# The first attention of a four-layer kernel: tokens and keys by sequences instead of halves, with part of that work inside its loop of heads

### What does this kernel compute?

```python
# B, S, D = 4, 256, 128; four layers of attention and a mixture of experts
x = x + L0_xattn(layernorm(x), ctx, lens, W_q, W_k, W_v, W_o)    # "a0", 8 heads of 16
x = x + L0_ffn(layernorm(x), ...)                                # "f0", top 2 of 8 experts + a shared one
x = x + L1_xattn(layernorm(x), ctx, ctx, ...)                    # "a1"
...
def L0_xattn(queries, keys, lens, W_q, W_k, W_v, W_o):
    Q, K, V = (heads(t @ W.T) for t, W in ((queries, W_q), (keys, W_k), (keys, W_v)))
    scores = einsum('hbqd,hbkd->hbqk', Q, K) / sqrt(16)
    scores = where(arange(256) < lens[:, None], scores, NEG)     # by keys
    attn = softmax(scores) * (arange(256) < lens[:, None])       # by queries
    return merge_heads(einsum('hbqk,hbkd->hbqd', attn, V)) @ W_o.T
```

### What does the change do?

Tokens of the first attention now go in four pieces of 256 (one sequence each), the keys in three (256, 256, 512). The queries of sequences 2 and 3, the second half of the keys, the values, half of the mask row and the query mask move into the steps of the loop of heads. Each of the three parts is written to DRAM once, and the reads repeat it into the rows that use it: one write and three reads per piece and side, where there were three writes and one read per half and side. The query parts stand in `W` instead of `spare`. ScalarE issues the loads of the context and the lengths, the small tables load behind the second piece, and TensorE does 16 turns of a unit matrix first of all.

```diff
-LATER = {2: 14, 3: 21}
+LATER = {"a0": {2: 2, 3: 6}, "a2": {2: 14, 3: 21}, "a3": {2: 14, 3: 21}}
...
-        parts0 = spare[:, :].bitcast(bf16).rearrange("p (c t) -> p c t", c=3)
+        parts0 = W[:, 0:2, :].rearrange("p e c -> p (e c)")[:, 0:1536].bitcast(bf16).rearrange("p (c t) -> p c t", c=3)
...
+        def keys_piece(p):
+
+            return (slice(0, 256), slice(256, 512), slice(512, TOK))[p]
...
-            sp.dma_start(x[:, 0:4, :], x_tiles[:, 0:4, :]).then_inc(sem("ld.x0"), 16)
+            sp.dma_start(x[:, 0:2, :], x_tiles[:, 0:2, :]).then_inc(sem("ld.x0"), 16)
             sp.dma_start(aw[:, 0:2, :], A["aw"][0:2].rearrange("w i o -> i w o")).then_inc(sem("ld.qk"), 16)
-            for c in range(2):
-                sp.dma_start(cT[:, 512 * c:512 * (c + 1)], A["ctxT"][:, 512 * c:512 * (c + 1)]).then_inc(sem(f"ld.ctx{c}"), 16)
+            sp.dma_start(x[:, 2:4, :], x_tiles[:, 2:4, :]).then_inc(sem("ld.x1"), 16)
             sp.dma_start(aw[:, 2:4, :], A["aw"][2:4].rearrange("w i o -> i w o")).then_inc(sem("ld.aw"), 16)
-            sp.dma_start(x[:, 4:8, :], x_tiles[:, 4:8, :]).then_inc(sem("ld.x1"), 16)
-            sp.dma_start(leni[:, :], bass.AP(A["lens"].tensor, 0, [[0, 128], [1, B]])).then_inc(sem("ld.lens"), 16)
...
+            def first_out(side, p):
+
+                cols = keys_piece(p) if side else piece("a0", p)
+                sp.wait_ge(*at("a0", "kp" if side else "qp", p + 1))
+                sp.dma_start(scratch[side, 0:3, :, cols].rearrange("r p t -> p r t"), (parts if side else parts0)[:, :, cols])\
+                  .then_inc(written("a0", side, p)[0], 16)
+
+            def first_in(side, p):
+
+                H, d, _ = NARROW["a0"]
+                cols = keys_piece(p) if side else piece("a0", p)
+                sp.wait_ge(*written("a0", side, p))
+                if side and p == 2:
+                    sp.wait_ge(*keys_landed("a0", 0))
+                by_head = scratch[side].rearrange("r (i h) t -> r i h t", h=H)
+                for first, many, part in RUNS[side]:
+                    dst = (Qs, Ks)[side][d * first:d * (first + many), 0:H, cols]
+                    if part is None or many == 1:
+                        src = scratch[side].rearrange("r (i h) t -> (r i) h t", h=H)[d * (part or 0):d * ((part or 0) + many), :, cols]
+                    else:
+                        src = by_head[part:part + 1, :, :, cols].broadcast_to([many, d, H, cols.stop - cols.start])
+                    sp.dma_start(dst, src).then_inc((keys_landed if side else landed)("a0", p)[0], 16)
...
+            def mask_to_heads(c):
+                sp.wait_ge(sem("c.mask"), c + 1)
+                cols = slice(512 * c, 512 * (c + 1))
+                sp.dma_start(Ks[MASK_ROW:MASK_ROW + 1, 1:8, cols], Ks[MASK_ROW:MASK_ROW + 1, 0:1, cols].broadcast_to([1, 7, 512]))\
+                  .then_inc(keys_landed("a0", 2 * c)[0], 16)
...
-            stack_out("a0", 1, 0)
-            stack_out("a0", 0, 0)
-            stack_in("a0", 1, 0)
-            stack_in("a0", 0, 0)
-            sp.wait_ge(sem("c.mask"), 1)
-            sp.dma_start(Ks[MASK_ROW:MASK_ROW + 1, 1:8, :], Ks[MASK_ROW:MASK_ROW + 1, 0:1, :].broadcast_to([1, 7, TOK]))\
-              .then_inc(sem("ld.mask"), 16)
-            sp.wait_ge(*landed("a0", 0))
-            stack_out("a0", 1, 1)
-            stack_out("a0", 0, 1)
-            stack_in("a0", 1, 1)
-            stack_in("a0", 0, 1)
+            mask_to_heads(0)
+            for p in range(2):
+                first_out(1, p)
+                first_out(0, p)
+                first_in(1, p)
+                first_in(0, p)
+            for dst, src in small:
+                sp.dma_start(dst, src).then_inc(sem("ld.small"), 16)
+            first_out(1, 2)
+            first_out(0, 2)
+            first_in(1, 2)
+            mask_to_heads(1)
+            first_in(0, 2)
+            first_out(0, 3)
+            first_in(0, 3)
+            sp.dma_start(aw[:, 4:12, :], A["aw"][4:12].rearrange("w i o -> i w o")).then_inc(sem("ld.aw2"), 16)
...
+            sp.wait_ge(*landed("a0", 2))
+            sp.wait_ge(*landed("a0", 3))
...
+                if name == "a0.2":
+                    maxima_parts("a0", [0])
+                if name == "a0.3":
+                    maxima_parts("a0", range(1, 4))
                     dispatch_tables()
...
-                    x_ready(dve, key, 0)
+                    dve.wait_ge(sem("ld.x0"), 16)
                     norm_stats(key, 0, x)
+                    mask_row(0)
                     norm_apply(key, 0, x, xn)
+                    dve.wait_ge(sem("ld.x1"), 16)
+                    norm_stats(key, 1, x)
                     dve.wait_ge(*at(key, "kt", 1))
-                    split(KT, slice(0, 512), "kp")
+                    split(KT, keys_piece(0), "kp")
+                    norm_apply(key, 1, x, xn)
                     query_parts(key, 0)
-                    dve.wait_ge(*at(key, "kt", 2))
-                    split(KT, slice(512, TOK), "kp")
-                    x_ready(dve, key, 1)
-                    norm_stats(key, 1, x)
-                    norm_apply(key, 1, x, xn)
-                    mask_row()
-                    values(key)
+                    split(KT, keys_piece(1), "kp")
                     query_parts(key, 1)
-                    masks()
...
                     late_half = key != "a0"
-                    for hf, start in LATER.items() if late_half else ():
-                        if i == start - 4 and hf == 2:
+                    if key == "a0":
+                        if i == 3:
+                            dve.wait_ge(*at(key, "kt", 2))
+                            split(KT, keys_piece(2), "kp")
+                        if i == 5:
+                            values(key)
+                        if i == 9:
+                            mask_row(1)
+                        if i == 12:
+                            masks()
+                    for hf, start in LATER[key].items():
+                        if late_half and i == start - 4 and hf == 2:
                             weights(BEFORE[key], 1)
-                        if i == start:
+                        if i == start and not late_half:
+                            dve.wait_ge(sem("ld.x2"), 16)
+                            norm_stats(key, hf, x)
...
+            def fill_rows(side, c):
+
+                dst = big[96:128, 8192 * side:8192 * side + 4096].rearrange("p (h w) -> p h w", h=8)[:, :, 256 * c:256 * (c + 1)]
+                src = zrow if side else w1copy[1]
+                a.activation(dst, src[96:128, 0:256].unsqueeze(1).broadcast_to([32, 8, 256]), ACT.Copy).then_inc(sem("c.rows"), 1)
+
+            for c in range(2):
+                act.dma_start(cT[:, 512 * c:512 * (c + 1)], A["ctxT"][:, 512 * c:512 * (c + 1)]).then_inc(sem(f"ld.ctx{c}"), 16)
+            act.dma_start(leni[:, :], bass.AP(A["lens"].tensor, 0, [[0, 128], [1, B]])).then_inc(sem("ld.lens"), 16)
             act.wait_ge(sem("c.zrow"), 2)
-            fill(big[96:128, 0:4096], spare[96:128, 0:256], "c.rows")
+            fill_rows(1, 0)
+            fill_rows(0, 0)
...
                     project(key, (0,))
-                    copy_T(key, 0, nT[0])
-                    queries(key, 0)
+                    for hf in range(2):
+                        copy_T(key, hf, nT[0])
+                        queries(key, hf)
                     project(key, (1,))
-                    fill(big[96:128, 8192:12288], zrow[96:128, :], "c.rows")
                     fill(late[:, 0:4096], zrow[:, :], "c.rows")
-                    copy_T(key, 1, nT[0])
-                    queries(key, 1)
+                    fill_rows(1, 1)
+                    fill_rows(0, 1)
...
             pe.wait_ge(sem("c.const"), 1)
+            for i in range(16):
+                tr(bank[i % 2][:, 0:128], ident[:, :], ident[:, :])
...
                     keys(key, (0,))
-                    turn_norm(key, 0)
-                    queries(key, 0)
+                    for hf in range(2):
+                        turn_norm(key, hf)
+                        queries(key, hf)
                     keys(key, (1,))
                     values(key)
-                    turn_norm(key, 1)
-                    queries(key, 1)
                 ffn_key = AFTER[key]
-                pe.wait_ge(sem("st.k0"), 16 + 32 * LAYER_OF[key])
...
-                    if h == 0 and (b % 2 == 0 or key != "a0"):
-                        pe.wait_ge(*landed(key, b // 2 if key == "a0" else b))
-                    if h == 0 and b == 2:
-                        pe.wait_ge(sem("st.k1"), 16 + 32 * LAYER_OF[key])
+                    if h == 0:
+                        pe.wait_ge(*landed(key, b))
+                        pe.wait_ge(*keys_landed(key, b))
+                    if key == "a0" and h == 0 and b == 2:
+                        pe.wait_ge(sem("c.rows"), 5)
```

(125 more changed lines are left out.)

1 line of the change is left out of this document (added).

### What did one profiled run look like?

One profiled execution on the slowest core, in us unless ns is written; L12 is line 12 of the kernel. 1 busy time (PEld: TensorE's weight loads), 2 busy tenths in 40 slices (PEclk: granted clock), 3 DMA queues, 4 the chain that ended last, 5 costly groups with the idle time before them and its releaser, 6 DMA issues.

```text
span 742.3 us, 14428 instructions
## 1 busy us (share of the span) xinstructions
PE 626.3 (84%) x4792; PEld 483.3 (65%) x4792; DVE 418.3 (56%) x1426; ACT 375.6 (51%) x939; POOL 200.6 (27%) x372
## 2 busy tenths in 40 slices
PE   5399669999798998867888889996999978977895
PEld 3166569887565665656788656764899834545895
DVE  5676633434347558865543687673443578783412
ACT  5266325555264554685545455654333335754553
POOL 1223514040013001041233152115134052222335
PEclk9689679999999999999999999999899979997998
DMA  7699079210298776120168413332236613541141
GB/s 230 179 250 382 15 160 178 83 40 15 87 225 216 258 229 159 57 82 2 41 197 145 119 51 84 107 116 84 43 117 173 146 48 91 148 127 56 44 115 32
DMA packets 105972, 91.51 MB, mean 123 GB/s; under 512 B 11667, under 2 KB 97177, under 8 KB 105901
## 3 DMA queue, kind: packets, MB, share of 16 engines
q1 hardware_dynamic: 101964, 82.98, 41.9%
q0 software_dynamic: 3936, 7.62, 3.8%
HBM read 53.52 MB, written 36.31 MB: 121 GB/s over the span
## 4 chain that ended last, share of the span: by engine, by line
PE 52%; DVE 15%; POOL 10%; issue 10%; DMA 7%; ACT 4%; SPq 0%; POOLq 0%; DVEq 0%; ACTq 0%
PE bank L1978 10%; PE bank L1999 8%; PE bank L1816 4%; PE bank L1764 4%; PE bank L1799 3%; DVE negmax L953 3%; POOL rows_sorted L671 2%; PE bank L2109 2%; PE bank L2076 2%; PE bank L1913 2%; POOL late L697 2%; DVE xn L807 2%; DVE stats L797 1%; PE bank L1938 1%; POOL rstd L646 1%
## 5 line engine op out<-in xcount | busy, mean ns | idle before, releaser
L1999 PE MATMUL bank<-W,spare 128*128 128x128 f32 (+1 forms) x960 | 132.0, 282 | 2.9 <-ACT spare L1564 2.8
L1999 PEld LDWEIGHTS bank<-W,spare 128*128 128x128 f32 x960 | 121.0, 198 | 5.1 <-issue 2.7
L953 DVE TENSOR_REDUCE negmax<-bank 128x2 f32<-128x512 f32 x128 | 85.1, 688 | 21.6 <-PE bank L1764 16.7
L1479 ACT ACTIVATE late<-bank 128x512 f32<-128x512 f32 x120 | 70.6, 594 | 51.1 <-PE bank L1804 24.4
L1564 ACT ACTIVATE spare<-bank,W 128x128 f32<-128x128 f32 x224 | 63.6, 372 | 38.1 <-PE bank L1978 38.1
L671 POOL DMA_INDIRECT rows_sorted<-xn,idx x56 | 56.0, 999 | 96.6 <-DVE idx L1031 82.0
L1764 PE MATMUL bank<-big 128*128 128x256 bf16 x320 | 68.9, 290 | 14.1 <-DVE negmax L953 13.2
L1799 PE MATMUL bank<-big 128*128 128x256 bf16 x320 | 74.8, 285 | 1.5 <-ACT late L1479 1.2
L1612 ACT ACTIVATE big<-big,r 128x256 f32<-128x256 f32 x64 | 31.9, 500 | 47.3 <-DVE r L1300 46.1
L1764 PEld LDWEIGHTS bank<-big 128*128 128x128 bf16 x320 | 27.7, 102 | 37.6 <-DVE negmax L953 24.5
L1816 PE MATMUL bank<-late 128*32 128x256 f32 x480 | 44.6, 404 | 0.1
(11 more groups left out here) (289 smaller groups left out, 1352.3 us busy)
## 6 DMA issues: line engine op xcount, KB each, us to landing
W<-in_f_wx SPq DMA_DIRECT2D x25, 578.0 KB, 6.9
late<-bands_scratch SPq DMA_DIRECT2D x8, 1024.0 KB, 5.7
W<-in_f_wx SPq DMA_DIRECT2D x8, 514.0 KB, 3.5
big<-parts_scratch SPq DMA_DIRECT2D x4, 768.0 KB, 7.0
bands_scratch<-zrow SPq DMA_DIRECT2D x4, 768.0 KB, 12.8
big<-parts_scratch SPq DMA_DIRECT2D x12, 256.0 KB, 4.0
stage<-rows_sorted SPq DMA_DIRECT2D x11, 256.0 KB, 3.2
rows_sorted<-stage SPq DMA_DIRECT2D x9, 256.0 KB, 3.5
```

Source lines behind the costliest of these rows:

```text
L953: ins = v.tensor_reduce(negmax[:, g % 2, :, j], bank[i % 2][:, :].rearrange("p (t k) -> p t k", t=2), AX.X, ALU.max, negate=True)
L1479: a.activation(PTs[j % NPT][:, :, :], bank[2 + j % 2][:, :].rearrange("p (c q) -> p c q", c=2), ACT.Exp)\
L1999: ins = mm(dst[:, 128 * place_:128 * (place_ + 1)], hidB[n % 3][:, c, :], w2[:, 128 * c:128 * (c + 1)], start=c == 0, stop=c == FC - 1)
```

### What were the times without the change?

| | us |
|---|---|
| time, median of 3 runs (lowest to highest) | 743.22 (741.5 to 743.96) |
| the profiled execution's own time | 744.19 |
| its span | 742.3 |
| TensorE matmuls busy / VectorE busy in the span | 626.3 / 418.3 |
| before the loop, VectorE: split of 512 columns in three parts | 0.43 + 0.69 + 0.43 + 0.69 |
| statistics and aggregation of 4 tiles of tokens | 0.86 + 0.38 |
| the normalisation of 4 tiles of tokens | 1.12 to 1.68 |
| the mask row of 4 sequences | 1.80 |
| the values' 8 copies | 0.24 + 1.46 |
| `madd2` and `qmask` | 0.42 + 0.61 |

### Did it help?

New time over old: 1.0221, so slower.

The changed kernel takes 758.85 us (753.92 to 764.3), the kernel before 741.67 us over the runs made beside it (737.33 to 745.56). The ratio is 1.0221, with a 95% interval from 1.0184 to 1.0258: slower, by about 16 us by that ratio and 17.2 between the two medians. The profiled execution of the changed kernel took 759.07 us, with a span of 757.3.

What follows compares the result with a forecast made beforehand. The first 65 us were bound by the parts' DRAM round trip and VectorE's order, later by TensorE. A 13.5 us earlier start, less 9 and 1, plus 2, was put at about 5.2: 743.2 - 5.2 = 738.0 us, range 732.5 to 742.5.

Steps and rivals of the forecast that it cites:

- the read of a piece put at 5 us: Before the first attention's loop: three smaller reads estimated at 5 us, against 7.0 for 768 KB, giving first scores at about 19.
- the queries' split: Ahead of the loop: the first piece's queries, on 256 columns with the context issued earlier, split by 11.5 us.
- My strongest way to a loss: First attention's loop: late reads stall units 8 and 16, loop ends 3 us later, 746 us; slower overall had chance 0.07.
- I allowed one microsecond: First attention's loop: a low clock, 0.67 where TensorE was half busy, may last longer and take back one microsecond.
- 13.5 - 9 - 1 + 2: Loop's end: first maximum 13.5 us earlier, less 9 for moved work, less 1 for clock, plus 2 for quicker round trip.
- VectorE's moved work: Steps 2 to 12 of the loop: about 11 us moved in, 2 into idle time, 9 lengthening the loop.
- The two microseconds that I added for a quicker first round trip: First attention: a quicker first round trip of the parts through DRAM may give two us more gain.
- behind step 13 the pace is TensorE's alone: Loop of the first attention after step 13: TensorE sets the pace as before, so no further gain or loss was counted.
- The round trip and VectorE's order ahead of the loop: First 65 us: parts' DRAM round trip and VectorE's fixed order come first as limit, holding maxima to about 33.3 to 64.9.
- what the first attention lost stayed to the end: After the loop: routing and mixture follow one after another, so the loop's shift, a forecast 5.2 us gain, reaches the end.

### Why was the prediction wrong?

I forecast a gain of about 5 us and gave a slower kernel a chance of 0.07; the kernel became about 16 us slower, 758.85 us against 741.67.

- **The cause of the loss.** The changed kernel writes each bf16 part to DRAM once and lets the read repeat it: one transfer for three copies of the first query part and one for two copies of the second, with the number of copies as the outermost dimension. The traces show such a transfer on as many DMA engines as its outermost dimension has entries. No view names the engines, but the shares fit that count: from 17 to 20.9 us the DMA share is 0.21 of 16 engines (a little above three) at 50 GB/s, from 24 to 25 us, when by this reading only the transfer of two copies is left, 0.15 (a little above two) at 39 GB/s. Each of 3 engines then has 128 rows of 512 bytes to read (3 copies of 16 rows of 8 heads, divided by 3), and 2 of them 128 rows more. As an estimate, at a third of 50 GB/s to an engine 128 rows, 65.5 KB, take 3.9 us, and the two transfers one behind the other 7.9. With each copy read by a transfer of its own, bytes and packets unchanged, the kernel took 744.08 us against 743.75 for the kernel before in the runs beside it; with this part alone put into the kernel before, 761.91 us against the same 743.75.
- **It is the outermost dimension, not the repetition.** With the query parts stacked and the key parts in every second row of DRAM, read by transfers of 3 and 2 outermost entries but without any repetition, the kernel took 758.47 us; with the same addresses read 16 rows to a transfer, 746.71 us. The Trainium skill says it in "DMA: Bandwidth & Descriptors", section "Why a DMA increments its semaphore by 16 and not by 1": the number of engines is the largest one up to 16 that divides the slowest dimension, not of size 1, of both sides. By that rule the reads here get 3 and 2 engines, those of 96, 48, 32 and 16 rows 16; the traces agree, with 0.21 of 16 engines busy in the one and 140 GB/s in the other.
- **The failed step: the read of a piece put at 5 us.** I took that from the 7.0 us of a 768 KB read and made it smaller with the bytes. That row was of a read over 96 rows of partitions; the new ones had another form. The first piece's query reads, issued from 15.07 us on, let the scores begin at 25.28 us and not at 19: 10.2 us where I had 5. With the query parts stacked again and read in one transfer of 96 rows, the scores began 4.7 us after its issue (20.87 against 16.17), so 5 us was right for the form that I took it from. Another 1.1 us of the delay is that the queries' split ended at 12.6 us and not at 11.5. I had seen the three reads in the diff and asked for their bytes only.
- **The second miss: what slow reads do to the engine that issues them.** My strongest way to a loss named late landings for units 8 and 16, the first of the second and third sequence, with the loop 3 us later. SyncE itself stood still: the six issues of a piece took 7.85 us, and the second piece's parts, split by 15.6 us, were written only at 20.94. Each following piece came late again: TensorE waited 8.50, 2.89, 5.06 and 1.14 us for the four pieces, 17.6 in all, against 4.04 and 2.30, 6.3 in all, with the query parts stacked and read in one transfer. The loop ended 12.75 us later than before.
- **The clock: lower and for longer than allowed for.** I allowed one microsecond. The granted clock was 0.50 from 30 to 40 us, the lower level of 1.2 GHz all of the time, and 0.67 from 40 to 60, where it was 0.67 and 0.97 before; TensorE had been idle in waits ahead of both. How much of the 12.75 us this is was not measured by itself.
- **What the rest of the change is worth: less than forecast.** (My terms, 13.5 - 9 - 1 + 2, give 5.5 us; I had written 5.2.) With the query parts stacked again and everything else as changed, the first maximum came at 21.50 us, 11.8 earlier and not 13.5. The loop took 41.5 us where it took 31.7, 9.9 more by the unrounded times. Of these, 9.0 are there at step 13, as I had added for VectorE's moved work: the fourteenth maximum starts 19.3 us after the first (40.77 against 21.50), where it started 10.3 us after it before. That leaves the loop's end 1.9 us earlier (63.01 against 64.93), and 742.54 us against 743.75, a ratio of 0.9973 (0.9913 to 1.0032): a gain that can't be told from none. The two microseconds that I added for a quicker first round trip did not come, and the third piece held TensorE for 2.30 us: its queries were split at 33.75 us and its scores began at 44.62. That behind step 13 the pace is TensorE's alone was thus wrong too: it waited for a transfer.
- **What held.** The round trip and VectorE's order ahead of the loop were the limit; the start of the loop moved earlier by 11.8 us once the reads ran on 16 engines; the moved work took 9.0 us of it back by step 13; and what the first attention lost stayed to the end: 12.75 us at the end of its loop, 11.8 at the last send of rows.

### What carries over to other kernels?

Before a DMA is priced by its bytes, read the outermost dimension of both sides: a copy count of 3 in front leaves a 192 KB read the pace of 3 engines, here 50 GB/s, while the same copies behind 128 partitions, or as transfers of 16 rows, cost nothing like it. A transfer that is slow on few engines also holds the engine that issues it, so it delays transfers that have nothing to do with it. Work moved from ahead of a loop into steps in which its engine is already nearly full comes back nearly in full: here some 11 us of VectorE's work cost 9.0 us, and 11.8 us of earlier start gave 1.9 us of earlier end.

### What did the runs show of the hardware that was not expected?

- A low DMA share with a constant rate is the sign of a transfer on few engines: 0.21 and 50 to 53 GB/s with packets of 512 bytes, and 0.21 and 51 GB/s with packets of 1,024. The rate did not rise with the packets' size. With two engines left it was 0.15 and 39 GB/s.
- Issues are not free when the few engines are behind: three reads took 12.34 and 13.88 us to issue with 1,024-byte packets, 6.7 to 7.2 us with 512-byte packets, and about 0.6 us each where the rows went to 16 engines. Large transfers do it too: in the kernel before, two issues that write 960 KB of zeros each took 10.87 us. The issues stretched by the time that the rows took, as if SyncE could only go on when the engines had taken them; what sets that point was not tried.
